# Attention steps in pairs over two PSUM banks, fp32 value products, first keys sent early, one buffer for the FFN taps

**Profile.** How to read it: one execution, slowest core, us unless ns; L and a number is a source line. 1 busy time by engine, 2 the same in 40 slices (tenths; PEclk the granted TensorE clock), 3 DMA queues, 4 the chain that set the end, 5 groups by cost and what they waited for, 6 DMA issues and landing times.

```text
span 753.2 us, 14436 instructions
## 1 busy us (share of the span) xinstructions
PE 629.7 (84%) x5234; PEld 425.1 (56%) x5234; DVE 528.0 (70%) x1429; ACT 399.3 (53%) x906; POOL 141.3 (19%) x193
## 2 busy tenths in 40 slices
PE   3455666768999899989999899999998999788696
PEld 2223344554767566656676566656665767465464
DVE  5465477856787878788888878778877887645411
ACT  3123333535566556655665567466756566345353
POOL 6022012121122102120203020302021111111212
PEclk9555686658999999999999999999999999899889
DMA  9100131202000300020001100110012000000000
GB/s 267 57 28 16 57 111 55 86 26 67 1 29 3 96 4 29 2 78 22 29 3 57 43 29 2 43 57 23 7 37 64 1 29 2 8 1 2 7 1 8
DMA packets 35945, 28.01 MB, mean 37 GB/s; under 512 B 3801, under 2 KB 32481, under 8 KB 35874
## 3 DMA queue, kind: packets, MB, share of 16 engines
q1 hardware_dynamic: 35154, 25.65, 11.2%
q10 hardware_dynamic: 720, 1.44, 0.7%
HBM read 19.73 MB, written 7.34 MB: 36 GB/s over the span
## 4 chain that ended last, share of the span: by engine, by line
PE 59%; DVE 15%; issue 12%; ACT 8%; POOL 4%; DMA 1%; SPq 0%; POOLq 0%; ACTq 0%; DVEq 0%
PE pY L1583 13%; PE pS L729 8%; PE pT L804 6%; PE pG L819 4%; PE pT L729 4%; PE pS L793 4%; PE pZ L1553 4%; PE pZ L1555 2%; PE pZ L1554 2%; DVE pt L1228 2%; PE pG L729 2%; PE pG L767 2%; PE pG L820 2%; ACT hh L1641 1%; DVE sx L1221 1%
## 5 line engine op out<-in xcount | busy, mean ns | idle before, releaser
L1583 PE MATMUL pY<-hh,w2e 128*128 128x256 f32 x480 | 152.7, 400 | 0.0
L1641 ACT ACTIVATE hh<-pZ,cols 128x256 f32<-128x256 f32 x235 | 111.6, 475 | 72.7 <-PE pZ L1555 72.5
L1736 POOL TENSOR_TENSOR acc<-acc,ym 128x256 f32<-128x256 f32 x64 | 47.0, 735 | 295.5 <-DVE ym L1699 295.5
L1213 DVE TENSOR_REDUCE mx<-pS 128x8 f32<-128x512 f32 x96 | 66.2, 690 | 42.4 <-PE pS L793 42.2
L1041 ACT CAST pt<-pT 128x512 f16<-128x512 f32 x96 | 56.2, 586 | 57.8 <-PE pT L804 57.1
L1228 DVE TENSOR_TENSOR pt<-pT,pt 128x512 f16<-128x512 f32 x96 | 65.8, 686 | 22.1 <-ACT pt L1041 21.7
L1583 PEld LDWEIGHTS pY<-hh,w2e 128*128 128x128 f32 x480 | 74.3, 193 | 9.7 <-issue 3.0
L1553 PE MATMUL pZ<-x6h,w1e 128*128 128x256 f16 x235 | 66.2, 282 | 10.7 <-ACT hh L1641 10.2
L819 PEld LDWEIGHTS pG<-vb,pt 128*64 128x64 f16 x768 | 46.5, 117 | 44.9 <-DVE pt L1228 33.1
L819 PE MATMUL pG<-vb,pt 128*64 128x36 f16 x768 | 55.5, 194 | 19.5 <-DVE pt L1228 12.0
L1048 ACT ACTIVATE pr<-sx 128x512 f32<-128x512 f32 x96 | 60.3, 630 | 21.0 <-DVE sx L1221 20.2
(11 more groups left out here) (227 smaller groups left out, 1216.7 us busy)
## 6 DMA issues: line engine op xcount, KB each, us to landing
k_scratch<-kh SPq DMA_DIRECT2D x48, 128.0 KB, 1.8
ks<-k_scratch SPq DMA_DIRECT2D x96, 64.0 KB, 2.0
sx<-in_x SPq DMA_DIRECT2D x16, 128.0 KB, 3.0
stage<-in_w1e SPq DMA_DIRECT2D x8, 256.0 KB, 3.7
w2e<-in_w2e SPq DMA_DIRECT2D x8, 256.0 KB, 4.0
xT<-in_xT SPq DMA_DIRECT2D x8, 128.0 KB, 2.3
cT<-in_cT SPq DMA_DIRECT2D x8, 128.0 KB, 2.8
x<-in_x SPq DMA_DIRECT2D x8, 128.0 KB, 2.7
```

Source lines behind the costliest of these rows:

```text
L1583: nc.tensor.matmul(down_bank(k, J, e), k.w2e[:, cols], k.hh[:, e % 2, j, :], start=(j == 0), stop=(j == EB - 1)).then_inc(k.down_b, 1)
L1641: nc.scalar.activation(k.hh[:, e % 2, j, :], up_bank(k, J, n), ACT.Relu, bias=k.cols[:, B1COL + b:B1COL + b + 1]).then_inc(k.up_read, 1)
```

**Starting point.**

| What | Value |
|---|---|
| Time, median of 3 (lowest to highest) | 753.58 us (753.27 to 754.39) |
| The profiled execution: its own time, its span | 755.0 us, 753.2 us |
| PE busy, mean granted clock | 629.7 us (84%), 0.904 |
| DVE busy | 528.0 us (70%) |
| ACT busy | 399.3 us (53%) |
| POOL busy | 141.3 us (19%) |
| Chain that ended last | PE 59%, DVE 15%, issue 12%, ACT 8%, POOL 4%, DMA 1% |

**Computes.**

```python
x = _layernorm(x + _L0_attn_ref(x, ...))           # 16 heads, causal, v = x
x = _layernorm(x + _L0_xattn_ref(x, ctx, ctx, ...))  # 16 heads
x = _layernorm(x + _L0_ffn_ref(x, ...))            # int8 x ternary, conv of 3 taps, silu
x = _layernorm(x + _L1_attn_ref(x, ...))           # 1 head, rotary
x = _layernorm(x + _L1_xattn_ref(x, ctx, ctx, ...))  # 16 heads
x = _layernorm(x + _L1_ffn_ref(x, ...))            # 1 head, then 8 experts of 512

att = softmax(einsum('bhqd,bhkd->bhqk', q, k) * 8 ** -0.5)   # the three multi-head blocks
y = einsum('bhqk,bhkd->bhqd', att, v)
```

**Patch.**

- The probabilities and the values of the multi-head attentions stay fp32, with no split: a step has 8 fp32 products in place of 16 fp16 ones, and they write alternately to the lower and the upper 64 PSUM partitions. The score products alternate likewise.
- Even steps use pS and odd steps pT, each for its scores and then for its transposed probabilities; the steps of a tile are issued in pairs. The output is normalised straight from pG.
- The first keys (k0) of a job are projected, split and sent through DRAM during the job ahead on the same stream, at an earlier place; the transposed inputs are loaded earlier.
- The three taps of the convolution read one buffer at three offsets instead of three shifted copies; the two tiles use pS and pT, and the scale of each token is written beside them by a small product.
- The tables of planned times are new, with a correction per job and place (NUDGE).

```diff
-START = [21.2, 95.25, 169.3, 243.35, 317.4, 391.45, 465.5, 539.55]
-STRETCH = [1.35] * JOBS
-EXPERTS_AFTER = [1.5, 1.3, -1.0, 1.1, 1.5, 1.4, 1.2, 12.9]
-UNIT = [1.43, 1.44, 1.44, 1.44, 1.43, 1.43, 1.44, 0.41]
-SETUP = 1.473
-STEP = 2.4
+START = [10.2, 79.825, 146.9, 214.15, 282.55, 350.95, 422.5, 490.075]
+STRETCH = [1.4029, 1.3816, 1.3916, 1.412, 1.4212, 1.4301, 1.3891, 1.3926]
+EXPERTS_AFTER = [1.5, -4.0, -4.0, -4.0, 0.9, -2.9, -4.0, 11.3]
+UNIT = [1.391, 1.31, 1.313, 1.103, 1.445, 1.298, 1.229, 0.49]
+SETUP = 1.0554
+BEGIN = (0.0, 1.4, 3.8, 5.2)
 GATES = 5.0
-WHEN = {"keys": 0.0, "values": -4.1, "spread0": 4.9, "mha0": 6.5, "k2": 19.1, "ln0": 20.1, "x1": 23.3,
-        "spread1": 26.5, "mha1": 27.6, "o1": 40.6, "y1": 42.2, "ln1": 42.4, "quantise": 44.0, "xq": 46.2,
-        "conv": 51.4, "ln2": 62.5, "x3": 64.7, "rope": 64.0, "sha0": 67.1, "ln3": 71.9, "x4": 74.5, "spread2": 77.2,
-        "mha2": 78.5, "o2": 92.0, "y2": 93.2, "ln4": 94.0, "x5": 96.6, "sha1": 98.5, "x6": 106.1, "end": 108.0}
+WHEN = {"load": -14.78, "k0": -7.89, "keys": 0.0, "values": 1.34, "spread0": 1.53, "mha0": 4.16, "k2": 14.27,
+        "ln0": 14.62, "x1": 17.2, "spread1": 19.35, "mha1": 21.21, "o1": 31.41, "y1": 32.58, "ln1": 32.34,
+        "quantise": 29.8, "xq": 37.17, "conv": 38.48, "ln2": 49.18, "x3": 51.55, "rope": 53.27, "sha0": 56.74,
+        "ln3": 62.36, "x4": 64.57, "spread2": 67.35, "mha2": 68.79, "o2": 78.99, "y2": 80.23, "ln4": 80.34,
+        "x5": 83.9, "sha1": 86.98, "x6": 95.08, "end": 97.52}
+NUDGE = {
...
-    k.vb0 = sb("vb0", [P, 2 * SEQS, PAIRS, 2 * VW], F16)
-    k.vb1 = sb("vb1", [P, 2 * SEQS, PAIRS, 2 * VW], F16)
-    k.vb2 = sb("vb2", [P, 2 * SEQS, PAIRS, 2 * VW], F16)
+    k.vb0 = sb("vb0", [P, 2 * SEQS, PAIRS, VW])
+    k.vb1 = sb("vb1", [P, 2 * SEQS, PAIRS, VW])
+    k.vb2 = sb("vb2", [P, 2 * SEQS, PAIRS, VW])
     k.x0 = sb("x0", [P, TILES, D])
     k.xT = sb("xT", [P, CT])
...
+def step_bank(k, s, i):
+    return (bank_s(k, s), bank_t(k, s))[i % 2]
 def attended_view(k, s):
-    return bank_g(k, s)[:, 0:PAIRS * 2 * VW].rearrange("p (a l h d) -> p a l h d", a=PAIRS, l=2, h=2)
+    return bank_g(k, s)[:, 0:PAIRS * VW].rearrange("p (a h d) -> p a h d", a=PAIRS, h=2)
 def values_of(k, m, s):
...
-    def load():
-        xs = ins["x"].rearrange("(n b s) d -> n s b d", b=SEQS, s=S)[J.n]
+    def load_T():
         lo = J.n * ST
         sp.dma_start(toks(k.xT[:], s), ins["xT"][:, lo:lo + ST]).then_inc(k.loaded_T[s], 16)
         sp.dma_start(toks(k.cT[:], s), ins["cT"][:, lo:lo + ST]).then_inc(k.loaded_T[s], 16)
+    def load():
+        xs = ins["x"].rearrange("(n b s) d -> n s b d", b=SEQS, s=S)[J.n]
         sp.dma_start(k.x0[:, own(s)], ins["x"].rearrange("(n t p) d -> n p t d", t=TS, p=P)[J.n]
                      ).then_inc(k.loaded[s], 16)
         sp.dma_start(k.xdup[s][0:S], xs).then_inc(k.loaded[s], 16)
@@ -680,7 +724,10 @@
     def spread_keys(n, hl):
-        sp.wait_ge(k.lo_done[s], J.split(f"k{n}"))
+        if n:
+            sp.wait_ge(k.lo_done[s], J.split(f"k{n}"))
+        else:
+            sp.wait_ge(k.k0_lo[s], J.times(1, 1))
         dst = k.k_scratch[n][s].rearrange("(d a b) t -> a d b t", a=2, b=2)
         for twin in range(2):
             sp.dma_start(dst[twin], hl[:, s]).then_inc(spread[n][s], 16)
@@ -696,20 +743,25 @@
     if J.c == 0:
         yield 1.0 + 5.0 * s
+        load_T()
+        load()
     else:
-        yield Job(J.n - 2).at("sha1", 3.0)
+        yield J.at("load")
+        sp.wait_ge(k.bank_filled[s], J.filled("sv1") - len(FILLS))
+        load_T()
+        yield J.at("k0", -0.5)
         sp.wait_ge(k.s_v[s], J.times(8, 0))
         sp.wait_ge(k.s_exp[s], J.times(2, 0))
         sp.wait_ge(k.v_biased[s], J.times(1, 0))
-    load()
-    yield J.at("keys", 1.5)
+        load()
+    yield J.at("k0", 1.5)
     spread_keys(0, k.kh)
-    yield J.at("keys", 1.9)
-    spread_keys(1, k.kh1)
-    yield J.at("keys", 3.5)
+    yield J.at("k0", 3.5)
     if J.c == 0:
         sp.wait_ge(k.zeroed, 2)
     stack_keys(0, J.times(2, 1))
+    yield J.at("keys", 1.9)
+    spread_keys(1, k.kh1)
     yield J.at("keys", 3.9)
     stack_keys(1, J.times(1, 1))
     yield J.at("k2", 1.4)
...
     def scores(m, i):
         t, half = i // 2, i % 2
-        if i:
-            pe.wait_ge(k.shifted[s], 2 * J.times(3 * STEPS, STEPS * m + i))
-        else:
+        bank = step_bank(k, s, i)
+        if i > 1:
+            pe.wait_ge(k.probs_in[s], J.times(3 * STEPS, STEPS * m + i - 1))
+        elif i == 0:
             pe.wait_ge(k.stack_q[s], 2 * J.times(3, m + 1))
             pe.wait_ge((k.stack_k0, k.stack_k1, k.stack_k0)[m][s], 64 * J.times((2, 1, 2)[m], (1, 1, 2)[m]))
-            pe.wait_ge(k.values_lo[s], 2 * J.times(3, m + 1))
+            if m == 0:
+                pe.wait_ge(k.values_x[s], J.times(2, 2))
+            else:
+                pe.wait_ge(k.values_c[s], J.times(4, 2 * m))
         if m == 0:
-            mm(S_, k.identb[:], k.causalb[:, None, :].to_broadcast([P, HEADS // 2, S]), True, True)
-        for b in range(NB):
-            lo = s * ST + t * P + b * S
-            for g in range(2):
-                last = nc.tensor.matmul(S_[S * b:S * b + S, 256 * g:256 * g + 256],
+            mm(bank, k.identb[:], k.causalb[:, None, :].to_broadcast([P, HEADS // 2, S]), True, True)
+        for g in range(2):
+            for b in range(NB):
+                lo = s * ST + t * P + b * S
+                last = nc.tensor.matmul(bank[S * b:S * b + S, 256 * g:256 * g + 256],
                                         k.qs[:, 2 * half + g, lo:lo + S], k.ks[m][:, 2 * half + g, :, lo:lo + S],
                                         start=(m > 0), stop=True, skip_group_check=True)
         last.then_inc(k.scores[s], 1)
@@ -798,40 +854,46 @@
     def transpose_probs(m, i):
         n = J.times(3 * STEPS, STEPS * m + i)
         pe.wait_ge(k.exps[s], n + 1)
-        if i:
-            pe.wait_ge(k.probs_lo[s], n)
         for p in range(PAIRS // 2):
-            last = nc.tensor.transpose(T_[:, p * P:(p + 1) * P], k.pr[:, s, n % 2, p * P:(p + 1) * P], ident)
+            last = nc.tensor.transpose(step_bank(k, s, i)[:, p * P:(p + 1) * P], k.pr[:, s, n % 2, p * P:(p + 1) * P], ident)
         last.then_inc(k.probs_T[s], 1)
     def attend(m, i):
         n, t, half = J.times(3 * STEPS, STEPS * m + i), i // 2, i % 2
-        pe.wait_ge(k.probs_lo[s], n + 1)
+        pe.wait_ge(k.probs_in[s], n + 1)
         if i == 2:
-            pe.wait_ge(k.out_sum[s], 2 * J.times(3 * TS, TS * m + t))
-        for b in range(NB):
-            for p in range(PAIRS // 2):
-                pair = half * PAIRS // 2 + p
-                o = G_[S * b:S * b + S, pair * 2 * VW:(pair + 1) * 2 * VW]
-                v = k.vb[m][:, SEQS * s + NB * t + b, pair, :]
+            pe.wait_ge(k.out_norm[s], J.times(3 * TS, TS * m + t))
+        for p in range(PAIRS // 2):
+            pair = half * PAIRS // 2 + p
+            for b in range(NB):
                 tok = slice(p * P + S * b, p * P + S * b + S)
-                nc.tensor.matmul(o, k.pt[:, s, n % 2, 0, tok], v, start=True, stop=False, skip_group_check=True)
-                last = nc.tensor.matmul(o[:, 0:VW], k.pt[:, s, n % 2, 1, tok], v[:, 0:VW],
-                                        start=False, stop=True, skip_group_check=True)
+                last = nc.tensor.matmul(G_[S * b:S * b + S, pair * VW:(pair + 1) * VW], k.pt[:, s, n % 2, tok],
+                                        k.vb[m][:, SEQS * s + NB * t + b, pair, :],
+                                        start=True, stop=True, skip_group_check=True)
         last.then_inc(k.attended[s], 1)
     def multi_head(m):
-        for i in range(STEPS + 2):
-            if i >= 2:
-                yield J.at(f"mha{m}", STEP * i - 0.4)
-                attend(m, i - 2)
-            if i < STEPS:
-                yield J.at(f"mha{m}", STEP * i)
-                scores(m, i)
-            if 1 <= i <= STEPS:
-                yield J.at(f"mha{m}", STEP * i + 0.1)
-                transpose_probs(m, i - 1)
+        at = f"mha{m}"
+        for t in range(TS):
+            for i in (2 * t, 2 * t + 1):
+                if t:
+                    yield J.at(at, BEGIN[i])
+                    scores(m, i)
+                    yield J.at(at, BEGIN[i - 2] + 3.9)
+                    attend(m, i - 2)
+                else:
+                    yield J.at(at, 0.3 * i)
+                    scores(m, i)
+                if i % 2:
+                    yield J.at(at, BEGIN[i - 1] + 2.6)
+                    transpose_probs(m, i - 1)
+            yield J.at(at, BEGIN[2 * t + 1] + 2.6)
+            transpose_probs(m, 2 * t + 1)
+        yield J.at(at, BEGIN[2] + 3.9)
+        attend(m, 2)
+        yield J.at(at, BEGIN[3] + 3.9)
+        attend(m, 3)
...
     def conv(i):
-        if i:
-            pe.wait_ge(k.hid_done[s], J.times(TS, i))
-        else:
-            pe.wait_ge(k.xq_shifted[s], J.times(2, 2))
```

(209 more changed lines are left out.)

57 lines of the change are left out of this document (23 added, 34 removed), and 31 rows, old and new, of the table NUDGE.

**Outcome.** Slower: a run takes 1.2% more time than it did.

The changed kernel took 763.41 us (median of 4 runs, 761.37 to 765.02), the kernel before 753.99 us (4 runs, 753.27 to 754.44): a ratio of 1.0124, 95% interval 1.0098 to 1.0151. It became slower by 9.4 us.

The account below looks back on a forecast made before the run. The prediction took TensorE as the bound where the change acts, and one job's chain before that and in the last job. Savings of 32 us, 14 us and 7 us made 753.6 - 53 = 700 us, range 682 to 718.

Parts of the forecast that it names:

- the conv products stay: On TensorE, the products of the convolution: claimed to stay as they were, with no time given for them.
- Attended products about even on PE: Each attention step on PE: 8 fp32 products at 0.58 us replace 16 fp16 ones at 0.53 us, about even.
- The rival that the prediction priced: fp32 attended products don't overlap across halves, 1.15 us per step instead of 0.53, 760 us; chance of slower 0.03.
- Scores 1 to 2 us faster per job through alternating halves: Score products on PE: alternating halves should save 1 to 2 us per job of 12 steps.
- DVE's subtraction of the low halves gone: On DVE, each of 96 steps loses a subtraction of 0.686 us, 65.8 us, also a link of its chain.
- 14 us for the first 190 us: The thinly filled start of the kernel, where one job's chain sets the time: 14 us less.
- seven spacings: Time between successive jobs: seven spacings, each losing 1.6 us of PE and 3 us of idle, 32 us less.
- the last job's chain: The last job, where the chain of one job sets the time: 7 us less.
- 1.6 us of PE's work: PE's part of the saving in each of the seven spacings between jobs: 1.6 us.
- 3 us of PE's idle time: Idle part of each spacing's saving: PE's 4.45 us of idle in 70 us should fall by about 3 us.

**Why the prediction was wrong.**

The forecast was 700 us (682 to 718) from 753.6, with 0.95 for faster. The kernel took 763.41 us against 753.99 before, slower by 9.4 us.

**The main cause is one line that the prediction left out of its sum.** With the taps read from one buffer, the tokens of a tile are interleaved, and ACT's copy of the transposed hidden values from PSUM to SBUF also reorders them. It writes elements of 2 bytes in turn to two places 128 bytes apart, and takes 2.44 us instead of 0.59 us, 16 times. PE, the engine that bounds the kernel, waited 34.8 us for it instead of 3.2 us. With nothing changed but the order in which this copy walks its elements (the same elements to the same places, in the order of the destination) the changed kernel took 724.49 us instead of 763.41, and with the walk at a stride put into the kernel before, that took 783.3 us instead of 752.67. The cause is worth 38.9 us in the one kernel and 30.6 us in the other, more than the 9.4 us that were lost. The prediction said of this part only that "the conv products stay", which they did; it passed over the copy behind them, in which the change rearranged the dimensions, and priced it at nothing. The forecast would have missed without it too: 724.49 us lies above its range, for the reasons under the sum below.

It is the writes: with reads of PSUM at a stride of 64 elements and writes in order, the kernel before kept a copy of 587 ns and took 753.93 us (ratio 1.0014, 0.9990 to 1.0038), while the slow copy of the changed kernel read PSUM in order. An element of the slow walk takes 2.44 us / 512 = 4.8 ns, one of the walk in order 0.59 us / 512 = 1.15 ns. The Trainium skill says in Advanced Engine Details and Errata, section Memory Cachelines (SBUF Cachelines), that SBUF has lines of 16 bytes, and "Need at least two hits on a cacheline to absorb SRAM access latency". The traces agree as far as they go: each write of the slow walk, 128 bytes away from the one before it, falls into another such line. Only this distance was tried, so no run here shows how long a line is.

**Why so short an instruction costs so much.** The copy stands between PE's transposes and the products that read it, with little else placed between them in PE's only queue, so most of its length is idle time of PE. More went with the clock. In one case PE stood still from 234.50 to 237.04 us. The granted clock was 1.00 (2.4 GHz) up to 237 us and 0.50 (1.2 GHz, its lower level) from 239 to 241 us, where 32 value products took 1.98 us instead of the 1.15 us of the kernel before. From 190 to 610 us the granted clock was 0.90 to 0.99 in all six stretches of 70 us with the slow copy, and 1.00 in five of them (0.93 in the sixth) with nothing changed but the copy's walk. Over the whole run PE's time without work fell by 23.3 us and its busy time by 15.9 us for the same instructions. Which part of those 15.9 us is the clock alone was not separated.

**Attended products about even on PE: near, by luck.** The prediction set 8 fp32 products (probabilities times values) against 16 fp16 ones, 0.58 us against 0.53 us per step. The 0.53 us was mis-derived: a step has 8 of each of the two kinds of fp16 product, and (29.7 + 28.5) / 438 x 8 is 1.06 us. That sum is too high in its turn, as the two kinds run interleaved and time in which both are busy counts twice. Half the number of products at twice the price came out near the true cost, which is luck. The timeline of before has the 16 in 0.51 us from the first start to the next instruction:

```profile
355.65 0.20 PE L819 MATMUL pG<-vb,pt 128*64 128x36 f16 x1
...
356.16 0.28 PE L1553 MATMUL pZ<-x6h,w1e 128*128 128x256 f16 x1
```

The price of the new ones held: 32.6 / 848 = 0.038 us per record in the stretch from 190 to 540 us, against 0.036 us taken from the value projections, and 0.59 us to the next start in the timeline. So the new products are dearer by 0.08 us per step, about 1 us per job of 12 steps.

The rival that the prediction priced, fp32 products that don't overlap across halves at 0.072 us per record and 760 us in all, did not come. What the overlap is worth was measured. With the fast copy and with all score and attended products of a step written to one half of the PSUM partitions and then all to the other, the kernel took 748.91 us instead of the 724.96 us of alternating halves, and the attended products 86.0 us instead of 62.4: 0.056 us per record and 24 us, not 0.072 and 60. Of the gain over the 752.67 us of the kernel before, 3.8 us are left without the alternation. The Trainium skill, TensorE: Matmul & The Clock Gate, Part 3: Packing small matmuls — row/col tiling, says that products that fill only part of the array (K or M under 128) can run concurrently in it at different tile positions. The traces agree for these products of 64 columns of weights, by the 62.4 us against 86.0.

**Scores 1 to 2 us faster per job through alternating halves: too much.** All score products took 45.4 us before and 40.9 us after, 0.6 us per job, and without alternation 42.0 us. The order alone was worth 1.1 us in all; what the other 3.4 us come from was not tried.

**DVE's subtraction of the low halves gone: right.** DVE's busy time went from 528.0 to 447.0 us.

**The sum, without the slow copy.** The prediction named 14 us for the first 190 us, 32 us for seven spacings and 7 us for the last job's chain. The first addition of each job's experts on POOL marks the jobs: in the kernel before, the first of them started at 170.0 us and the last at 711.7 us. In the changed kernel with the copy walked in order they stood at

```profile
L1762 POOL TENSOR_TENSOR xr<-x x8: 722/723/727, 145.3 to 681.4; 128x256 f32<-128x256 f32 x8
```

so the stretch up to the first mark gained 24.7 us (170.0 to 145.3), the seven spacings 5.6 us (541.7 to 536.1) and the stretch behind the last mark 0.7 us (41.5 to 40.8), 31.0 us in all and not 53. The seventh mark lay at

```profile
644.42 0.72 POOL L1729 TENSOR_TENSOR xr<-x 128x256 f32<-128x256 f32 x1
```

in the kernel before and at

```profile
624.74 0.72 POOL L1762 TENSOR_TENSOR xr<-x 128x256 f32<-128x256 f32 x1
```

in the changed kernel with the fast copy. So the last spacing, behind which no further job comes, gained 10.6 us (67.3 to 56.7), and the six before it lost 5.0 us (474.4 to 479.4).

All three terms were mis-sized. The start was undersized by 11 us. There PE is half idle at a granted clock of 0.5 to 0.9, so shorter chains should pay in full, but the first job is also planned earlier and its keys are sent earlier, and which of these brought the 24.7 us was not tried. The last job gained 11.3 us, with its spacing and what follows it, and not 7. The spacings between full jobs are the term that failed: they lost 5.0 us where most of the 32 us was forecast. Each was to lose 1.6 us of PE's work, and the 0.6 us that the scores gave per job were used up by the 1 us of the attended products. Each was also to lose 3 us of PE's idle time, and that stayed. From 190 to 610 us PE stood unbusy for 29.4 us in the kernel before and for 31.0 us in the changed kernel with the fast copy, although DVE was relieved of 7 to 16 us in each 70. PE was 93% busy in these stretches. Its largest waits there had been for the experts' hidden values (6.1 us in the 420), for the single-head exponential (3.9 us) and for the experts' sum on POOL (2.9 us), none of which the change is aimed at. Afterwards they were for the experts' hidden values (4.9 us), for the quantised FFN values (5.7 us) and for the query split on DVE (3.6 us). Outside these stretches PE's wait for the layer norm's x on DVE grew, from 2.3 us before to 15.0 us in the whole run, of which 2.8 us lie between 190 and 610 us. Whether another order of the queues would remove these waits was not tried.

**What to carry to other kernels.**

Where a diff turns a contiguous copy into one with rearranged dimensions, look at the order of the walk on the side that is written: walk in the order of the destination and let the source be strided, or put the permutation into the identity of a transpose that is there anyway; here either was worth 38 to 39 us. Price every instruction whose access pattern changed, not only those that the change is about, and most of all one that stands alone between two instructions of the bounding engine. Where the bounding engine was 93% busy, work taken from another engine bought nothing that shows. The gain came at the thinly filled start and in the last job, and alternating column halves kept the fp32 products from costing 24 us more.

**What the runs showed of the hardware.**

- ScalarE, PSUM to SBUF, 128x512 bf16: 0.59 us contiguous, 0.59 us with PSUM read at strides of 2 and of 64 elements, 2.44 us with writes alternating between places 128 bytes apart. Whether other distances cost the same was not tried.
- Gaps of up to 2.5 us in PE's work, two per job, went along with a mean granted clock of 0.898 instead of 0.930. 32 fp32 products with 128x64 weights took 1.15 us at a granted clock of 1.00 and 1.98 us at 0.50.
- fp32 products with 128x64 weights and 18 columns, 1536 records: 62.4 us busy with alternating column halves, 86.0 us in the order of one half after the other.
